# Gated cross attention with a routed feed-forward: transposes of the routed blocks by DMA, and other moves

**Profiler page.** The page is one execution under the profiler, slowest core; times in us unless marked ns, Lnnn a source line. Parts: engine busy times, 40 slices in busy tenths (PEclk is TensorE's granted clock), DMA queues, the critical chain, the costliest instruction groups (busy, mean ns, idle before and its releaser), DMA issues.

```text
span 510.6 us, 9678 instructions
## 1 busy us (share of the span) xinstructions
PE 460.4 (90%) x2861; PEld 282.3 (55%) x2862; DVE 237.0 (46%) x421; ACT 222.8 (44%) x369; POOL 191.9 (38%) x254
## 2 busy tenths in 40 slices
PE   5659999999899599886999999999999999999980
PEld 3325556565556266543566666666666666666650
DVE  3575959586789984454122222222222222222220
ACT  2755868686565255543233333333333333333320
POOL 1560111111132832224444444444444444544431
PEclk9998999999999799999799999999999999999997
DMA  5945322222768377775444444444444444444433
GB/s 178 339 153 186 122 85 82 82 91 78 233 188 212 106 198 181 200 191 106 92 80 88 84 83 83 82 82 82 82 82 82 82 82 82 82 82 82 83 41 42
DMA packets 38422, 59.65 MB, mean 117 GB/s; under 512 B 4736, under 2 KB 22592, under 8 KB 38400
## 3 DMA queue, kind: packets, MB, share of 16 engines
q0 software_dynamic: 11040, 24.65, 27.8%
q1 hardware_dynamic: 27360, 34.70, 20.8%
HBM read 36.27 MB, written 23.07 MB: 116 GB/s over the span
## 4 chain that ended last, share of the span: by engine, by line
PE 54%; DMA 19%; issue 7%; DVE 6%; ACT 5%; POOL 3%; SPq 2%; POOLq 1%; DVEq 0%; ACTq 0%
DMA out_rows<-y,idx_s 16%; PE bank L1111 9%; PE bank L1114 9%; PE bank L1112 9%; PE bank L970 7%; PE bank L1122 5%; PE bank L1123 5%; PE bank L1124 5%; DVE W L746 2%; POOL W L474 1%; DVE negmax L721 1%; DMA stage<-in_L_ffn_Wd_s 1%; DMA xg<-x2n_rows,idx_g 1%; DMA x2n_rows<-W 1%; ACT W L518 1%
## 5 line engine op out<-in xcount | busy, mean ns | idle before, releaser
L447 POOL DMA_INDIRECT out_rows<-y,idx_s x55 | 91.8, 1669 | 170.1 <-ACT y L602 119.2
L1111 PE MATMUL bank<-W,xT 128*128 x312 | 95.3, 313 | 1.1 <-issue 1.0
L1112 PE MATMUL bank<-W,xT 128*128 x312 | 95.3, 313 | 0.0
L602 ACT ACTIVATE y<-bank,wcol 128x512 f32<-128x512 f32 x55 | 37.8, 687 | 101.0 <-DMA out_rows<-y,idx_s 58.5
L922 DVE TENSOR_TENSOR h<-bank,silu_g 128x352 f32<-128x352 f32 x55 | 28.7, 523 | 104.4 <-ACT silu_g L607 104.4
L607 ACT ACTIVATE silu_g<-bank 128x352 f32<-128x352 f32 x55 | 25.5, 464 | 116.8 <-PE bank L1114 116.7
L926 DVE TENSOR_TENSOR hT<-bank,hT 128x384 f16<-128x384 f32 x55 | 30.6, 557 | 90.2 <-ACT hT L611 90.0
L1114 PE MATMUL bank<-W,xT 128*128 x312 | 72.0, 313 | 0.0
L1122 PE MATMUL bank<-W,hT 128*128 (+1 forms) x165 | 64.1, 389 | 7.7 <-DVE hT L926 7.7
L1123 PE MATMUL bank<-W,hT 128*128 (+1 forms) x165 | 63.9, 387 | 0.0
L1124 PE MATMUL bank<-W,hT 128*128 (+1 forms) x165 | 63.5, 385 | 0.0
(11 more groups left out here) (142 smaller groups left out, 764.9 us busy)
## 6 DMA issues: line engine op xcount, KB each, us to landing
stage<-in_L_ffn_Wg SPq DMA_DIRECT2D x16, 352.0 KB, 3.1
stage<-in_L_ffn_Wu SPq DMA_DIRECT2D x16, 352.0 KB, 4.0
W<-in_x SPq DMA_DIRECT2D x4, 1024.0 KB, 7.4
stage<-in_L_ffn_Wd SPq DMA_DIRECT2D x16, 256.0 KB, 4.5
out_rows<-W SPq DMA_DIRECT2D x16, 256.0 KB, 2.1
x2n_rows<-W SPq DMA_DIRECT2D x16, 256.0 KB, 2.0
W<-in_ctx SPq DMA_DIRECT2D x4, 512.0 KB, 5.2
stage<-in_L_ffn_Wd SPq DMA_DIRECT2D x16, 96.0 KB, 5.4
```

Source lines behind the costliest of these rows:

```text
L447: g.indirect_dma_start(out, bass.IndirectOffsetOnAxis(ap=idx_s[:, i:i + 1], axis=0), y[:, i, :], None, compute_op=ALU.add).then_inc(s_sc, 16)
L602: a.activation(y[:, i, :], PY[:, :], ACT.Copy, scale=wcol[:, bass.ds(n, 1)]).then_inc(s_y, 1)
L1111: t.matmul(bank[:, 0:H], hi, gu_w(off, HI, m, c), start=(c == 0), stop=False)
L1112: t.matmul(bank[:, 0:H], hi, gu_w(off, LO, m, c), start=False, stop=False)
```

**Old kernel.**

- median of 3 runs: 511.6 us (510.02 to 512.7)
- span of the profiled execution: 510.6 us
- PE busy: 460.4 us
- DVE busy: 237.0 us
- ACT busy: 222.8 us
- POOL busy: 191.9 us
- DMA, software queue (POOL): 24.65 MB
- DMA, hardware queue (SP): 34.70 MB

**Task.**

```python
def _L0_xattn_ref(teacher_logits, teacher_features, Wq, bq, Wk, bk):
    query = einsum('bnc,dc->bnd', teacher_features, Wq) + bq
    key   = einsum('bnc,dc->bnd', teacher_features, Wk) + bk
    attention = softmax(einsum('bnd,bmd->bnm', query, key))
    return einsum('bln,bmn->blm', teacher_logits, attention)

def _L0_ffn_ref(x, ...):                      # E = 8 experts, top 2, H = 352
    swiglu = lambda x, Wg, Wu, Wd: silu(x @ Wg) * (x @ Wu) @ Wd
    probs = sigmoid(x @ Wr + br + rb)
    top_v, top_i = top_k(probs, 2);  top_v = top_v / sum(top_v)
    w = sum(top_v[..., None] * one_hot(top_i, E), axis=-2)
    return swiglu(x, Wg_s, Wu_s, Wd_s) + sum_e swiglu(x, Wg[e], Wu[e], Wd[e]) * w[..., e:e+1]

x = x + tanh(g_xattn) * _L0_xattn_ref(layernorm(x), ctx_1024, ...)
x = x + tanh(g_ffn)   * _L0_ffn_ref(layernorm(x), ...)
```

**Modification.** The rows that the routed blocks gather become fp16 pairs, high and low half side by side, 1024 values a row. POOL makes them (`split_rows`) after each tile's normalisation, into `x2hl`, from which SP stores them. The gathered tile `xg` (three buffers instead of two, six blocks ahead) is then transposed as it is by one DMA on SP's queue into `xT` (`turn_x`), and h, split by ACT (`h_hi`) and DVE (`h_lo`) before it is transposed, by another (`turn_h`); PE, ACT and DVE no longer take part in either transpose for routed blocks. Gate, up and y alternate between two sets of PSUM banks, and down of a routed block stands two blocks behind. Indices are read from `tok` and `tgt` directly. Shared blocks add to the output with a plain accumulating DMA that doesn't wait for the one before; `s_sc` becomes two semaphores by parity. The first x batch is loaded in four tiles, the biases on ACT's queue, the second batch and context ahead of the shared weights. The shared weights' first half is converted in four pieces each by ACT and DVE inside step 0, the second half's DVE part in four pieces inside step 1 (`shared_piece`); POOL's conversion follows its first `scale_x`. SP stages the first routed weights behind the stores of batches 0 and 1. Logits stay in PSUM for all tiles and are read once. At block 5 `block_experts` comes ahead of `block_onehots`. All loops are written out.

```diff
-        PG, PU, PXT, PHT, PY = EB[0], EB[1], TP[0], TP[1], XM[1]
+        GATE, UP = (EB[0], TP[0]), (EB[1], TP[1])
+        def gu_banks(n):
+            i = n % 2 if n >= NT else 0
+            return GATE[i], UP[i]
+        def y_bank(n):
+            return XM[n % 2] if n >= NT else XM[1]
...
 # SP
+            def store_rows(b, q):
+                sp.wait_ge(s_rowl, NQ * b + q + 1)
+                sp.dma_start(x2n_rows[b * S + q * P:b * S + (q + 1) * P, :],
+                             x2hl[:, q % 2].rearrange("p l n -> p (l n)")).then_inc(s_st_n[q % 2], 16)
+            def turn_h(n):
+                r = n - NT
+                sp.wait_ge(s_hl, r + 1)
+                sp.wait_ge(s_dn, n - 1)
+                sp.dma_start_transpose(hT[:, n % 2], hl[:, n % 2].rearrange("p l n -> p (l n)")).then_inc(s_hturn[n % 2], 16)
+            def turn_x(n):
+                j = (n - NT) % XG
+                sp.wait_ge(s_xg[j], 16 * ((n - NT) // XG + 1))
+                sp.wait_ge(s_gu, n - 1)
+                sp.dma_start_transpose(xT[:, n % 2], xg[:, j, :]).then_inc(s_xt[n % 2], 16)
...
-            load_x(0)
+            for q in range(NQ):
+                sp.dma_start(x_sb[:, q * D:(q + 1) * D], x_v[0, :, q, :]).then_inc(s_x0[q], 16)
...
+            for n in range(NT, NT + 2):
+                turn_x(n)
+            for n in range(NT, NB):
+                if n + 2 < NB:
+                    turn_x(n + 2)
+                turn_h(n)
...
 # POOL
+            def split_rows(b, q):
+                i, n = q % 2, NQ * b + q
+                pool.wait_ge(s_x2n, n + 1)
+                stored_before(pool, s_st_n, b, q)
+                g.tensor_copy(x2hl[:, i, HI, :], x2n[:, i, :]).then_inc(s_rowh, 1)
+                pool.wait_ge(s_rowh, n + 1)
+                g.tensor_tensor(x2hl[:, i, LO, :], x2n[:, i, :], x2hl[:, i, HI, :], ALU.subtract).then_inc(s_rowl, 1)
             def step(s2, nx):
                 if s2 is not None:
                     for q in range(NQ):
                         scale_x2(s2, q)
+                        split_rows(s2, q)
                 if nx is not None:
                     scale_x(nx)
-            def gather(n, i):
-                need(pool, s_xt, n - NT - 1)
-                g.tensor_copy(idx_g[:, i:i + 1], tok[:, bass.ds(n - NT, 1)]).then_inc(s_idxg, 1)
-                wait_apart(pool, s_idxg, n - NT + 1)
-                g.indirect_dma_start(xg[:, i, :], None, x2n_rows, ...).then_inc(s_xg[i], 16)
+            def gather(n):
+                j = (n - NT) % XG
+                if n - XG >= NT:
+                    pool.wait_ge(s_xt[(n - XG) % 2], 16 * ((n - XG - NT) // 2 + 1))
+                g.indirect_dma_start(xg[:, j, :], None, x2n_rows, ...).then_inc(s_xg[j], 16)
-            def scatter(n, i):
-                g.tensor_copy(idx_s[:, i:i + 1], tgt[:, bass.ds(n, 1)]).then_inc(s_idxs, 1)
-                pool.wait_ge(s_idxs, n + 1)
-                need(pool, s_sc, 16 * n)
-                wait_apart(pool, s_y, n + 1)
-                g.indirect_dma_start(out, ..., y[:, i, :], None, compute_op=ALU.add).then_inc(s_sc, 16)
+            def add_shared(n):
+                pool.wait_ge(s_y, n + 1)
+                g.dma_start(out[n * P:(n + 1) * P, :], y[:, n % 2, :], accum_op=ALU.add).then_inc(s_sc[n % 2], 16)
+            def scatter(n):
+                if n == NT:
+                    all_landed(pool, s_sc, NT)
+                else:
+                    pool.wait_ge(s_sc[(n - 1) % 2], 16 * ((n - 1) // 2 + 1))
+                pool.wait_ge(s_y, n + 1)
+                g.indirect_dma_start(out, ..., y[:, n % 2, :], None, compute_op=ALU.add).then_inc(s_sc[n % 2], 16)
...
+            for n in range(NT - LEAD, NB):
                 if n + LEAD < NB:
+                    gather(n + LEAD)
+                if n < NT:
+                    add_shared(n)
+                else:
+                    scatter(n)
...
 # ACT
-                need(act, s_sc, 16 * (n - 1))
+                need(act, s_sc[n % 2], 16 * (n // 2))
...
+            def shared_piece(q):
+                if q == 0:
+                    act.wait_ge(s_stg[1], 64)
+                o, n = SHARED_AT + 2 * HALF + q * (HALF // NQ), HALF // NQ
+                a.activation(W[:, o:o + n], stage[:, 1, q * n:(q + 1) * n], ACT.Copy, scale=WSCALE).then_inc(s_shh[1], 1)
...
+            def routed_blk(n):
+                silu(n)
+                h_hi(n)
+                if n == NT:
+                    y_out(NT - 1)
+                elif n > NT + 1:
+                    y_out(n - 2)
...
 # DVE
                 elif n == 5:
+                    block_experts()
                     block_onehots()
-                    block_experts()
...
-            for k in (1, 0):
-                convert(SHARED_AT, k, s_shh[k], 0)
...
+            for n in range(NT, NB):
+                gated(n)
+                h_lo(n)
...
 # PE
+            for n in range(NT, NB):
+                offs.append(expert(n))
+                gate_up(n, offs[-1])
+                if n == NT:
+                    down(NT - 1, SHARED_AT)
+                elif n > NT + 1:
+                    down(n - 2, offs[n - 2 - NT])
+            for n in (NB - 2, NB - 1):
+                down(n, offs[n - NT])
```

More of the change, by code:

```diff
@@ L194, in flamingo_block @@
         s_wqk = sem("s_wqk")
-        s_par = sem("s_par")
+        s_par, s_bqk = sem("s_par"), sem("s_bqk")
         s_x = sem("s_x")
+        s_x0 = [sem(f"s_x0_{q}") for q in range(NQ)]
+        s_shl = sem("s_shl")
         s_ctx = sem("s_ctx")
@@ L266, in two_before, with all_landed @@
         def two_before(eng, s, b, q):
[L268 to L269 removed]
+            need(eng, s, NQ * b + q - 1)
         def stored_before(eng, s, b, q):
[L273 to L274 removed]
+            n = NQ * b + q
+            if n > 1:
+                eng.wait_ge(s[n % 2], 16 * (n // 2))
+        def all_landed(eng, s, n):
+            for i in range(2):
+                eng.wait_ge(s[i], 16 * ((n + 1 - i) // 2))
         def all_stored(eng, s, b):
@@ L455, in _ @@
                                 ALU.mult, ALU.add).then_inc(s_xn, 1)
+            step(None, 1)
             pool.wait_ge(s_stg[0], 64)
             g.tensor_scalar(W[:, SHARED_AT:SHARED_AT + HALF], stage[:, 0, :], WSCALE, None, ALU.mult).then_inc(s_shh[0], 1)
-            step(None, 1)
-            with pool.Fori(0, B - 2) as b:
+            for b in range(B - 2):
                 step(b, b + 2)
@@ L463, in _ @@
             all_stored(pool, s_st_x2, B - 1)
-            pool.wait_ge(s_pad, 16)
-            LEAD = 4
-            for n in range(2):
-                scatter(n, n % 2)
-            with pool.Fori(1, POS_BLOCK // 2) as r:
-                for i in range(2):
-                    scatter(2 * r + i, i)
+            for n in range(POS_BLOCK + 1):
+                add_shared(n)
             pool.wait_ge(s_b1h, 1)
@@ L585, in step @@
                     silu(0 if s1 is not None else 1)
-                if s2 is not None and nx is not None:
-                    all_stored(act, s_st_n, s2)
             def convert(slot, k, loads):
@@ L938, in _ @@
             step(None, 0, 1)
-            for k in (1, 0):
-                convert(SHARED_AT, k, s_shh[k], 0)
-            with dve.Fori(0, B - 2) as b:
+            for b in range(B - 2):
                 step(b, b + 1, b + 2)
@@ L1096, in table_rows, with gate_up @@
                 last.then_inc(s_tab, 1)
-            def gate_up(n, off, own=None, before={}):
-                if own is None:
-                    pe.wait_ge(s_xtl, n - NT + 1)
+            def gate_up(n, off, before={}):
+                if n >= NT:
+                    pe.wait_ge(s_xt[n % 2], 16 * ((n - NT) // 2 + 1))
+                    pe.wait_ge(s_h, n - 1 if n > NT else n)
                 for c in range(DC):
@@ L1161, in _ @@
             pe.wait_ge(s_wrl, 1)
-            with pe.Fori(0, B - 2) as b:
+            for b in range(B - 2):
                 step(b, b + 1, b + 2)
-            pe.wait_ge(s_cvl, 2)
+            pe.wait_ge(s_shl, 2 * NQ)
             step(B - 2, B - 1, None)
```

310 lines of the change are left out of this document (137 added, 173 removed).

**After the run.** New time over old: 0.937, so faster.

The kernel after takes **480.2 us** (median of four runs, 479.5 to 488.2); the kernel before took 512.2 beside it (510.0 to 513.7). The ratio is 0.937, with a 95% interval from 0.934 to 0.940. The profiled execution took 480.65 us, with a span of 478.9. The forecast was 490 with a range from 466 to 528. The time fell into the range, but several terms of the sum were off, on both sides.

What follows compares the result with a forecast made beforehand. PE bound the kernel before, the scatters' chain close behind; afterwards scatters would bind. Block 16's start, the way to the first routed scatter, the end, 38 pitches and 1.0 gave 258.7 + 38p, 490 us at p = 6.1; range 466 to 528.

Steps and rivals of the forecast that it cites:

- the pitch: Routed blocks: scatters p us apart, each waiting for the landing before; taken as p = 6.1, bounds 5.47 and 7.07.
- The rival in which PE still binds: Routed blocks: transposes and scatters hardly meet, so p is PE's 5.53 and the time 469 us; chance 0.25.
- the lift by the turns: Routed blocks: traffic of the two DMA transposes per block lengthens the scatters' pitch by 0.68 us, from 5.47 to 6.15.
- The splits: Attention: POOL's copy and subtraction, 2.4 us per tile, delay scales: +3.65 us in each of two steps, +2.5 in the last.
- pieces: Attention: weight conversions cut into eight pieces in later steps, 0.2 us of each coming through, +1.6 us.
- its serial chain per tile: Attention, last step: scale, normalise and split in series, 3.9 us per tile; +2.5 us after 1.1 is given back.
- The start itself: Start to 32 us: -2.0 and -0.5 us; at 32 us, conversions moved to later steps: -3.3 us.
- The shared blocks: Blocks 3 to 15: 12 x 5.86 = 70.3 us plus 2 for positions and table rows, -14.3 us from 86.6.
- the missing chain: Shared blocks: adds no longer wait for the landing before; counted as hidden, otherwise 1.2 us per block.
- The join of the stages: Block 15 to 16: first gather issued six blocks ahead, so gate and up begin 2.1 us after silu, not 10.6.
- The transpose stream: Rival, SP's queue: all 78 transposes in order bind, p 6.9 to 9.7, time 521 to 627 us; chance 0.18.
- my formula: Whole kernel: 232.8 + 16.2 + 8.7 + 38p + 1.0 = 258.7 + 38p us, p being the routed scatters' pitch.

**Why the prediction was right, and where it wasn't.**

**The mechanism of the forecast was right, by a narrow margin.** It said that scatters bind, with POOL waiting for each landing. Unchaining them took the pitch from 5.68 to 5.46, which is 38 x 0.227 = 8.6 of the 11 us between the medians; its profiled execution also reached the first scatter 5.6 us earlier, which that edit doesn't bring about. Putting 0.5 us into the chain took the pitch to 6.24 and cost 22.6 (502.8 - 480.2). PE and the x turn are close behind: the chain of the profile after runs through them. The rival in which PE still binds is refuted as a cause, though its pitch of 5.53 is near: it is what PE does as soon as the scatters let it.

**The pitch was mis-sized in one term.** I took 6.1: a flight of 5.3 and 0.77 from landing to issue, less almost nothing for the index copies. The flight, and with it the lift by the turns, was right (5.5 on the mean of the 19 that the profile gives, 5.9 at the median). The 0.77 was not a property of the scatter. It was the separate wait in the kernel before, which the diff takes out of `scatter`, and after it 0.27 is left. That is 0.5 us x 38 = 19 us, of which 38 x (6.10 - 5.68) = 16 show. I saw the line in the diff and priced the copies beside it instead.

**The splits were overpriced.** Row maximum to row maximum, the step without the low clock took 26.9 us before and takes 29.0 now, +2.0 where I had 3.65 + 0.8 for pieces; leaving out the splits takes 1.6 to 1.7 back. A split takes 1.85 us, not 2.4. The last step is +2.7 where I had +2.5; its serial chain per tile, which I put at 3.9 (the terms that I named add up to 4.0), is 3.53. Further, in the kernel before the granted clock was 0.57 from 36 to 44 us, with PE busy 5.70 of these 8 us and 4.96 of the 8 before them, while it waited behind the conversions of the earlier trace rows; that is near the lower of its two levels (1.2 of 2.4 GHz). It went away together with the gap, and I had not counted it. So the first of these two steps, 40.52 to 69.26 in the kernel before (28.7 us) and 33.99 to 62.90 in the one after (28.9), is nearly the same, splits and pieces included. Together -0.9 in place of +7. The start itself was right: the first energy of the second batch comes at 32.86 instead of 38.30, 5.4 earlier, where I had 5.8.

**The shared blocks were overpriced in the other direction.** I gave them 72.3 us; they take 79.5. I had named the point, that VectorE's next instruction might be held up as well. The one that I named, the hT subtraction, was not; the conversion behind it was, and the one-hots of block 6 (3.92 instead of 2.27 us). Blocks 6 and 7 together are 4.6 us longer than the 5.86 that I gave each; most of the rest is that the other blocks take 5.9 to 6.2. The Trainium skill (SBUF — State Buffer, Who interferes with whom) has the line between these two: a VectorE instruction with two SBUF inputs meets GpSimd's reads, one with at most a single SBUF input, outside the modes in which VectorE uses two ports, doesn't. The hT subtraction reads PSUM and SBUF and keeps its 0.55 us; the conversion reads two tiles in SBUF and takes 4.17. So the trace agrees. Two small tensor-scalars with one SBUF input were held as well (7.35 us in the earlier trace rows, 1.14 beside a split); whether they ran in such a mode, no run shows.

What the change did gain here, 7.1 us, has two parts. From silu 6 to silu 9 it is 28.1 to 24.4 us: the stall of the earlier trace rows became the shorter ones above. From silu 9 to silu 15 it is 39.6 to 36.2, and this I had credited to the missing chain. Neither the chain alone nor the chain with the form of the scatters brings it back (36.2 in both runs), so what freed these blocks stays open.

**The join of the stages was underpriced.** I had gate and up of block 16 begin 2.1 us behind silu of block 15. PE in order of time:

```profile
234.09 0.32 PE L1171 MATMUL bank<-W,wx 128*128 x1 [1.22 <-issue]
```

The busy time and granted clock of the next 3 us (the clock stands third from the end):

```profile
234.00:237.00 3.00, 2.90 (x12) 1.68 (x13) 0.00 (x0) 0.00 (x0) 1.42 (x2) 0.61 0.18 37
```

It begins 4.1 us behind (silu 15 is at 229.98), then the clock falls to 0.61 and to 0.82 in the 3 us after that, following a stretch with PE busy 8.44 of 10 us. And POOL's gather of block 22 had waited for an x turn with the first routed scatter behind it on the queue:

```profile
252.78 1.06 POOL L492 DMA_INDIRECT xg<-x2n_rows,tok  x1 [6.86 <-DMA wx<-xg]
```

I had passed the gather over as issued ahead. The first scatter came at 254.15 instead of 249.0, 24.2 us behind silu 15 where I had 18.3. In the other twelve profiled kernels of this document it came 19.7 to 22.3 us behind, with the clock low in one of them alone, so up to 4 of these 5.9 us belong to this one execution.

**The sum.** With the measured terms my formula is 254.15 + 38 x 5.684 + 8.76 + 1.75 (the run's own time less its span) = 480.7 us. Against the forecast the first scatter is 5.2 us late and the pitches are 15.8 short. The 490 was near because errors cancel: the attention's -7.9 against the shared blocks' +7.2, and the join's +5.9 against a part of the pitches' -15.8.

**The transpose stream** did not bind. Its premise was right: 1856 packets per block, where I had 1792. Its price was not: the copies in the run with doubled turns added 18 ns of an engine per packet, where I took 62 from much larger packets. What a turn does hold is SP's queue. Two per block take 65.7 of 140 us of it, four take 133.3, and then the kernel is slower than before, at p = 7.01, beyond the 6.72 that I gave as the turning point. So the rival was right that one queue can bind, and wrong in what fills it, as far as these rows tell.

The Trainium skill's 1309 ns for each 128x128 block (VectorE: DVE Perf Modes, The three transpose paths) is not borne out as a time in series: fourteen such pass per block within a pitch of 5.68 us, and twenty-eight within 7.01. The Trainium skill's 261 GB/s (DMA: Bandwidth & Descriptors, Latency and other measured facts) gave an estimated 1.76 us per block; no run here isolates that price.

**What to carry to other kernels.**

A chain of small DMAs from GpSimd is priced by what lies between a landing and the next issue, not only by the flight: read that distance from rows, and look in the diff for every semaphore instruction that enters or leaves it. Splitting such a transfer put a second issue into the chain here, 1.74 us, and left the landing about as long; what shortened the chain was fewer waits, or fewer turns beside the flights. Price a queue that only issues DMAs by the time that each issue holds it, and not by the bytes alone. When an instruction is held up beside another engine's work, ask of everything behind it where its operands lie: here it was the next ones with two inputs in SBUF that waited.

**What the runs showed of the hardware that was not expected.**

- With a semaphore instruction of its own in between, an indirect DMA starts 0.83 us behind the landing that it waits for, and 0.27 without.
- A scatter of 64 rows lands 4.7 us from its issue at the median, one of 128 in 4.8 without x turns beside it and in 5.2 with them.
- A DMA transpose held SP's queue for 1.2 us at the least, and mostly 1.2 to 2.5 with four per block.
- VectorE's tensor-scalar on 128x4 took 1.14 us instead of 0.16 beside GpSimd's subtraction of 512 columns, and both engines slowed down where VectorE's conversion met GpSimd's products: 4.17 for 2.42 us, and 8.73 for two where the first took 2.28. In the run with the adds as scatters the conversion alone lost, 8.85 us, and the same two products took 5.07.
- A turn of 256 KiB from SBUF to SBUF moves as (99504 - 60432) / 37 = 1056 packets (60432 are those of SP's queue with only two x turns), and its flight in the chain of waits was 7.4 to 8.6 us.
